# Attention numerators as f32 products, expert offsets read once per routed pass, and a new start order in a six-stage transformer kernel

## The chip, the cores and the metric

One Trainium2 chip, one core of it. The metric is the device time of one launch in microseconds (us). The kernel before took 949.25 us (median of 3 runs, 946.33 to 953.14).

## The reference

x holds 4 sequences of 256 tokens with 256 features each. Six stages are added to it in turn, each of a layer norm of x:

```
x = x + 0.5 * L0_ffn(ln(x))    # 16 experts of width 176, 4 per token, and a shared expert of width 704
x = x + L0_attn(ln(x))         # 16 heads of width 16, causal, q, k and v normalised
x = x + 0.5 * L0_ffn(ln(x))
x = x + 0.5 * L1_ffn(ln(x))    # 32 experts of width 96, up to 8 per token
x = x + L1_attn(ln(x))         # a convolution of 4 taps and a scan
x = x + 0.5 * L1_ffn(ln(x))
```

The attention, which the change touches, is for each head

```
scores = tau * normalised(q) @ normalised(k).T     # above the diagonal: -inf
p = softmax(scores)
out = nu * p @ normalised(v)
```

All of it is f32 in the reference.

## The kernel before

TensorE (PE in the profile) takes f16 here nearly everywhere: an f32 matrix is kept as two f16 matrices, the rounded one (`hi`) and what the rounding left (`lo`), and a product is three matmuls, hi by hi, hi by lo and lo by hi. The split is work for the other engines: ScalarE (ACT) makes most of the `hi` parts, VectorE (DVE) and GpSimd (POOL) subtract for the `lo` parts. Weights come in f32 through a staging ring of 12 slots and are split into `whi` and `wlo`, where they stay.

**Halves and passes.** The 1024 tokens are worked in two halves of 512. The feed-forward work is twelve passes, in the order of `PASSES` (line 59): for stage 0 a shared pass (6 units) and a routed pass (16 units) of the first half, then of the second, the same for stage 2, then four dense passes of 24 units for stages 3 and 5. A unit has a `gate` product, an `up` product, an activation and a `down` product; a routed unit also has a `turn` (transposes of its hidden values, line 1073). A routed unit takes two blocks of 128 slots, each block with one expert.

**Routing.** For a routed pass POOL sends each token's row, as f16 hi and lo, to its slots in `xs_dram` (`send`, line 748, 16 indirect DMAs for each half of a stage). Slots that get no token must be zero, so all of `xs_dram` is cleared once at the start (`blank`, line 631). SyncE (SP) brings the blocks back turned, one transposing DMA of 128 rows for each block (`load_xs`, line 653), into a ring of 3 units. Which expert a block has is known only on the chip: `eoff` holds 31 offsets for each routed pass. TensorE's sequencer reads two of them into registers ahead of every routed gate (line 1018) and works out from them where the weights of each matmul lie (an address operation and a register operation between the matmuls, at lines 1033 and 1087). There are 4 sets of registers, so a gate also waits for the `down` of 3 units earlier (`down_done`).

**Attention.** For each half 16 pairs of heads are worked. A pair has two `scores` (lines 1206 to 1211, four matmuls each), two exponentials on ACT (`p_exp`, f32 into `prob`), the split of both numerators, and `pv` (line 1233): 12 matmuls of a 128 by 128 f16 numerator block, as weights, with 34 columns, of which 16 are v rounded, 16 are what the rounding left, one is ones (for the sum of the softmax) and one is zero. The split of head 0 is on ACT (`p_hi`, line 947) and POOL (`p_lo`, line 773), of head 1 on DVE (lines 1584 and 1587). `v_hi` (line 922, ACT) and `v_lo` (line 1571, DVE) split v. `o_copy` (line 1628, DVE) takes the sums of two pairs out of the accumulator, and `o_add` (from line 1641, DVE) adds the two column halves, divides, and adds to x. Then the layer norm of the next stage runs (`ln_xn`, line 1365 on DVE, turned by line 1124 on PE), its routing logits (line 1141), and the next shared pass.

**Order.** Nothing is scheduled at run time. `make_threads` writes for each engine several lists of pieces, each in the order that the data demands; `ORDER` holds for each engine a string that says how the lists are interleaved ("s2 v2 g2" takes two pieces of list s, two of v, two of g), and `run` issues them. While the routed pass of one half runs, the attention of the other half is woven into it.

**Start.** SP's queue issues, in order: 4 tiles of x, four small DMAs of constants, the other half of x, `blank` (3968 KB), 6 pieces of shared weights, then expert weights in pieces of 304 KB.

Of the kernel before, what the change touches and what calls it, by code (L numbers as in the profile page):

```python
# [6 lines left out]
F16 = mybir.dt.float16  # L7
# [4 lines left out]
ds = bass.ds  # L12
# [18 lines left out]
IA = P  # L31
# [42 lines left out]
def make_threads():  # L74
# [6 lines left out]
    for u in range(UNITS):  # L81
# [10 lines left out]
        put("POOL", "l", "lo", u)  # L92
        put("PE", "g", "up", u)
# [57 lines left out]
    def qk_turn(t):  # L151
# [8 lines left out]
        put("ACT", "V", "v_hi", t)  # L160
        put("DVE", "U", "v_lo", t)

    def attn(h):
# [9 lines left out]
        for m in range(16):  # L173
# [4 lines left out]
            put("ACT", "H", "p_hi", n)  # L178
            put("POOL", "P", "p_lo", n)
            put("DVE", "H", "p_hi", n)  # L180
            put("DVE", "P", "p_lo", n)
# [74 lines left out]
    for h in range(HALVES):  # L256
# [1552 lines left out]
```

## Time and profile before

| | us |
|---|---|
| median of 3 runs | 949.25 (946.33 to 953.14) |
| the profiled execution, its own time | 948.45 |
| its span, first to last instruction | 946.6 |
| TensorE busy | 842.6 (89%) |
| VectorE busy | 705.9 (75%) |
| ScalarE busy | 469.7 (50%) |
| GpSimd busy | 416.6 (44%) |

The busy times of TensorE overlap themselves, since matmuls are pipelined; where it is busy for the whole of a stretch it is at its limit there, and a stretch where it is not has waits in it. PEclk is the granted clock of TensorE, 1.00 for the higher of its two levels. In a list of instructions the bracket at a row's end is the idle time of the engine ahead of it and what ended that idle time. PEld are TensorE's weight loads, PEldq the operations of its sequencer.

### The profile page before, as it was taken

What the parts mean: (1) busy time and instruction counts of PE and PEld (TensorE: products, weight loads), DVE (VectorE), ACT (ScalarE), POOL (GpSimd) and SP (SyncE); (2) the same over time, 40 slices, a digit from 0 to 9 for tenths busy, and PEclk for the clock granted to TensorE, in tenths of its full rate; (3) what the DMA queues carried; (4) which work ended last, traced back from release to release, by engine and by line L of the source; (5) the groups of instructions that cost most, each with busy time, mean ns of one, the idle gap of its engine ahead of it and who ended that gap; (6) DMA issues with size and microseconds to landing.
All of it is one profiled execution on the core that took longest, in us unless ns stands there. A gap on an engine that the chain in (4) does not pass through costs nothing.

```text
span 946.6 us, 20697 instructions
## 1 busy us (share of the span) xinstructions
PE 842.6 (89%) x6872; PEld 553.3 (58%) x6872; DVE 705.9 (75%) x1437; ACT 469.7 (50%) x884; POOL 416.6 (44%) x419
## 2 busy tenths in 40 slices
PE   1887898999658999887889999999998999999997
PEld 1466656777425777646665666655565545666664
DVE  5897536788877988744677798887988878875554
ACT  2867452688614788534676533254423543333332
POOL 3832377324777245387312772322452224423222
PEclk9999998999769999999999999999999999999999
DMA  9988534442222323936696432211111111122222
GB/s 301 376 183 193 141 117 121 115 103 63 73 75 77 76 72 85 285 119 145 165 263 206 123 108 60 67 46 56 45 56 46 59 45 45 56 66 73 68 67 67
DMA packets 123267, 106.62 MB, mean 113 GB/s; under 512 B 75672, under 2 KB 97944, under 8 KB 123168
## 3 DMA queue, kind: packets, MB, share of 16 engines
q1 hardware_dynamic: 117024, 88.51, 33.0%
q0 software_dynamic: 6144, 16.79, 5.7%
q8 instruction: 62, 1.02, 0.4%
q14 instruction: 37, 0.30, 0.1%
HBM read 58.98 MB, written 30.02 MB: 94 GB/s over the span
## 4 chain that ended last, share of the span: by engine, by line
PE 72%; issue 8%; DVE 7%; POOL 5%; DMA 3%; another core or an unknown queue 2%; ACT 2%; SPq 1%; POOLq 0%; DVEq 0%; ACTq 0%
PE ps L1058 28%; PE ps L1105 14%; PE ps L1033 11%; PE ps L1087 6%; PE ps L1249 2%; POOL xs_dram L748 2%; PE ps L1073 2%; DVE wlo L1382 2%; DMA scr<-ws_in 2%; DVE hid L1319 1%; PE ps L1211 1%; PE ps L1206 1%; PE ps L1280 1%; PE ps L1269 1%
## 5 line engine op out<-in xcount | busy, mean ns | idle before, releaser
L720 POOL TENSOR_TENSOR hh<-hid,hh 128x512 f16<-128x512 f32 x120 | 144.9, 1210 | 254.5 <-ACT hh L827 254.1
L1319 DVE SCALAR_TENSOR_TENSOR hid<-gtanh,ps 128x512 f32<-128x512 f32 (+2 forms) x184 | 114.5, 622 | 134.4 <-ACT gtanh L806 106.4
L806 ACT ACTIVATE gtanh<-ps 128x512 f32<-128x512 f32 (+2 forms) x184 | 100.4, 545 | 208.0 <-PE ps L1058 165.2
L1058 PE MATMUL ps<-xhi,whi 128*128 128x512 f16 x480 | 184.6, 385 | 15.2 <-DVE hid L1319 9.4
L1058 PE MATMUL ps<-xlo,whi 128*128 128x512 f16 x480 | 184.7, 385 | 0.0
L1058 PE MATMUL ps<-xhi,wlo 128*128 128x512 f16 x480 | 184.6, 385 | 0.0
L1105 PE MATMUL ps<-whi,hh 128*128 128x256 f16 x960 | 175.3, 273 | 5.1 <-POOL hh L720 5.1
L1033 PE MATMUL ps<-whi,xs_sb 128*128 x992 | 130.8, 245 | 37.3 <-issue 24.6
L1333 DVE SCALAR_TENSOR_TENSOR hid<-hid,ps 128x512 f32<-128x512 f32 (+2 forms) x184 | 114.3, 621 | 38.8 <-PE ps L1058 17.2
L1105 PE MATMUL ps<-wlo,hh 128*128 128x256 f16 x480 | 131.2, 273 | 0.0
L827 ACT ACTIVATE hh<-hid 128x512 f16<-128x512 f32 x120 | 75.2, 627 | 108.9 <-DVE hid L1325 68.3
L1033 PE MATMUL ps<-wlo,xs_sb 128*128 x496 | 118.1, 243 | 0.4 <-issue 0.4
L717 POOL TENSOR_TENSOR hp<-hid,hp 128x352 f16<-128x352 f32 x64 | 59.1, 924 | 122.5 <-ACT hp L817 122.2
L1105 PEld LDWEIGHTS ps<-whi,hh 128*128 128x128 f16 x960 | 94.2, 98 | 32.0 <-POOL hh L720 6.2
L1033 PEld LDWEIGHTS ps<-whi,xs_sb 128*128 128x128 f16 x992 | 70.6, 99 | 60.9 <-issue 49.2
L1058 PEld LDWEIGHTS ps<-xhi,whi 128*128 128x128 f16 x480 | 47.5, 99 | 68.3 <-issue 20.6
L1058 PEld LDWEIGHTS ps<-xhi,wlo 128*128 128x128 f16 x480 | 47.5, 99 | 58.3 <-issue 2.8
L748 POOL DMA_INDIRECT xs_dram<-xr,pos x64 | 65.6, 1025 | 32.3 <-issue 25.9
L763 POOL DMA_INDIRECT back<-ys_dram,pos x64 | 69.6, 1087 | 17.3 <-issue 15.3
L1325 DVE TENSOR_TENSOR hid<-hid,xs_sb 128x512 f32<-128x512 f32 x96 | 71.5, 745 | 5.2 <-DMA xs_sb<-c_dram 2.7
L1087 PE MATMUL ps<-whi,hh 128*128 x372 | 72.7, 275 | 1.4 <-ACT hh L834 1.4
L1058 PEld LDWEIGHTS ps<-xlo,whi 128*128 128x128 f16 x480 | 47.5, 99 | 42.9 <-issue 2.8
(205 smaller groups left out, 1484.8 us busy)
## 6 DMA issues: line engine op xcount, KB each, us to landing
ys_dram<-y_sb SPq DMA_DIRECT2D x60, 256.0 KB
xs_sb<-c_dram SPq DMA_DIRECT2D x64, 192.0 KB
scr<-w_in SPq DMA_DIRECT2D x28, 384.0 KB
scr<-we_in SPq DMA_DIRECT2D x32, 304.0 KB
xs_sb<-c_dram SPq DMA_DIRECT2D x64, 128.0 KB
xs_sb<-c_dram SPq DMA_DIRECT2D x64, 64.0 KB
xs_dram<-y_sb SPq DMA_DIRECT2D x1, 3968.0 KB, 15.1
scr<-ws_in SPq DMA_DIRECT2D x8, 384.0 KB
```

What stands on the lines that cost most here:

```text
L720: pool.tensor_tensor(hlo[:, k, :], hid[:, k % 2, :], hhi[:, k, :], ALU.subtract).then_inc(lo_done, 1)
L748: pool.indirect_dma_start(out=xs_dram, out_offset=bass.IndirectOffsetOnAxis(ap=pos[:, h, j, i:i + 1], axis=0), in_=xr[:, i, :], in_offset= ...
L763: pool.indirect_dma_start(out=back[:, slot, :], out_offset=None, in_=ys_dram[h], in_offset=bass.IndirectOffsetOnAxis(ap=pos[:, h, j, t:t + ...
L806: act.activation(gtanh[:, n % 2, 0:w], ps[:, G_BANK, 0:w], ACT.Tanh, scale=0.5 / W_SCALE)\
L827: act.activation(hhi[:, k, :], hid[:, k % 2, :], ACT.Copy).then_inc(hi_done, 1)
L1033: mm = pe.matmul(ps[:, bank, j * I0:(j + 1) * I0], xs_sb[:, slot + j, a + kc, :], w[:, ds(offset[k + j] + (EXP0 + kc * 2 * I0 + part), I0) ...
L1058: mm = pe.matmul(ps[:, bank, :], w[:, off:off + P], a[:, kc, t0:t0 + HN], start=(i == 0), stop=(i == 3 * KC - 1))
L1087: mm = pe.matmul(ps[:, Y_BANK + m % 2, D * b:D * b + D], hh[0:wide, k, at_h:at_h + P], w[0:wide, ds(offset[2 * (n % REGS) + b] + (EXP0 + 2 ...
L1105: mm = pe.matmul(acc[:, i, :], a[:, k, i * P:(i + 1) * P], w[:, off:off + D], start=(c == 0 and i % 2 == 0 and m == 0), stop=(c == NUM[r] ...
L1319: dve.scalar_tensor_tensor(out=hid[:, k, 0:w], in0=gtanh[:, k, 0:w], scalar=1.0, in1=ps[:, G_BANK, 0:w], op0=ALU.add, op1=ALU.mult).then_i ...
L1325: dve.tensor_tensor(hid[:, n % 2, :], hid[:, n % 2, :], fac[:, m % FRING, :], ALU.mult).then_inc(fac_done, 1)
L1333: dve.scalar_tensor_tensor(out=hid[:, k, 0:w], in0=hid[:, k, 0:w], scalar=scale, in1=ps[:, U_BANK, 0:w], op0=ALU.mult, op1=ALU.mult).then_ ...
```

## The change

It does four things.

1. `pv` multiplies f32 numerators with f32 v. Its matmuls are 6 for a pair in place of 12, with 17 columns (v and ones) in place of 34. The split of the numerators, the split of v and the first addition of `o_add` are gone, and `p_exp` waits for `pv` rather than for the split.
2. A new piece `experts` reads all 31 offsets of a routed pass into 31 registers, with one instruction, inside the last unit of the shared pass ahead of it, between its gate and its up. The address operations stand ahead of a piece's waits, not between its matmuls.
3. At the start the 6 pieces of shared weights, the other half of x and 2 pieces of expert weights stand ahead of `blank`. The four DMAs of constants are issued by ACT.
4. `load_xs` brings the two blocks of a unit with one transposing DMA of 256 rows.

`ORDER` has new strings for all five engines; of a string of PE, as an example, one line:

```diff
-        "s2 v2 g2 s2 g4 d g2 d g2 d g2 d2 g4 d g t g2 t d g2 d t g2 t g d t d g d g2 t g2 d t g2 d t g2 d t g2 v "
```

The rest of the diff, cut to its core:

```diff
+        if u + 1 in [UNIT[r] for r in RT_PASSES]:
+            put("PE", "g", "experts", [UNIT[r] for r in RT_PASSES].index(u + 1))
         put("PE", "g", "up", u)
...
-        put("ACT", "V", "v_hi", t)
-        put("DVE", "U", "v_lo", t)
...
-            put("ACT", "H", "p_hi", n)
-            put("POOL", "P", "p_lo", n)
-            put("DVE", "H", "p_hi", n)
-            put("DVE", "P", "p_lo", n)
             put("PE", "v", "pv", n)
...
     for g in range(NW0):
+        if g == NSH:
+            put("SP", "w", "load_x1", 0)
         put("SP", "w", "load_w0", g)
...
         if g == NSH + 1:
-            put("SP", "b", "blank", 0)
+            put("SP", "w", "blank", 0)
...
-                    for j in range(xs_loads(b)):
-                        rows = slice((2 * b + j) * P, (2 * b + j + 1) * P)
-                        sp_.dma_start_transpose(xs_sb[:, 2 * k + j, :, :], xs_dram[rows, :])\
-                            .then_inc(xs_loaded[k], 16)
+                    w = xs_loads(b)
+                    rows = slice(2 * b * P, (2 * b + w) * P)
+                    sp_.dma_start_transpose(xs_sb[:, k, :, 0:w * P], xs_dram[rows, :]).then_inc(xs_loaded[k], 16)
...
-                        act.wait_ge(p_los[j], m - 1)
+                        act.wait_ge(pv_done, m - 1)
...
                     if name == "gate":
-                        if c == 0:
-                            pe.wait_ge(eoff_ready, q_of(h, s) + 1)
-
-                        pe.wait_ge(down_done, n - REGS + 1)
                         for j in range(xs_loads(c)):
-                            pe.reg_load(at_expert[k + j], eoff[0:1, h, 2 * c + j:2 * c + j + 1])
-                            offset[k + j] = pe.snap(at_expert[k + j], min_val=(2 * c + j) // (HN // P) * EW,
-                                                        max_val=(E0 - 1) * EW)
+                            offset[n, j] = pe.snap(at_expert[2 * c + j], min_val=(2 * c + j) // (HN // P) * EW,
+                                                   max_val=(E0 - 1) * EW)
+                    part = 0 if name == "gate" else I0
+
+                    def weights(j, kc, w):
+                        return w[:, ds(offset[n, j] + (EXP0 + kc * 2 * I0 + part), I0)]
+
+                    for j in range(xs_loads(c)):
+                        for kc in range(KC):
+                            pe.lower_ap(weights(j, kc, whi))
+                            pe.lower_ap(weights(j, kc, wlo))
...
+                elif name == "experts":
+                    pe.wait_ge(eoff_ready, n + 1)
+                    pe.load(at_expert, eoff[0:1, n % 2, :])
...
                 elif name == "pv":
-                    pe.wait_ge(p_los[0], n + 1)
-                    pe.wait_ge(p_los[1], n + 1)
-                    pe.wait_ge(v_los, n // 8 * 2 + 2)
+                    pe.wait_ge(p_exped, 2 * n + 2)
+                    pe.wait_ge(v_scaled, n // 8 * 2 + 2)
...
-                            terms = [(a, kb) for kb in range(qb + 1) for a in (phi, plo)]
-                            for m, (a, kb) in enumerate(terms):
+                            for kb in range(qb + 1):
                                 col = qb * P if kb == 0 else T
-                                mm = pe.matmul(ps[:, S2, o:o + VW], a[:, n % 2, j, col:col + P],
-                                               vaug[:, 2 * b + kb, head, :], start=(m == 0), stop=(m == len(terms) - 1))
+                                mm = pe.matmul(ps[:, S2, o:o + VW], prob[:, n % 2, j, col:col + P],
+                                               vaug[:, 2 * b + kb, head, :], start=(kb == 0), stop=(kb == qb))
...
-                    dve.tensor_tensor(o, osum[:, :, at_heads, 0:HD + 1], osum[:, :, at_heads, HD + 1:VW], ALU.add)\
-                        .then_inc(o_step, 1)
```

**Where instructions move.** On PE, at the first routed gate of stage 0, the kernel before has this (`eoff` are the offsets, `whi` and `wlo` the weights, `xs_sb` a block's turned rows, `hh` the hidden values of the shared unit ahead):

```order
L1105 MATMUL ps<-whi,hh 128x256
L1018 TENSOR_LOAD eoff x2
L1033 ISA
L1033 MATMUL ps<-whi,xs_sb 128x176 x2
L1033 REGISTER_ALU
L1033 MATMUL ps<-wlo,xs_sb 128x176
```

The changed kernel has this at the same gate:

```order
L1092 MATMUL ps<-whi,hh 128x256
L986 ISA
L995 ISA
L996 ISA
L1010 MATMUL ps<-whi,xs_sb 128x176 x2
L1010 MATMUL ps<-wlo,xs_sb 128x176
```

The two loads ahead of the gate are gone, and so is what stood between its matmuls; the address operations stand together ahead of it. The load stands once, earlier, inside the last shared unit:

```order
L1034 MATMUL ps<-xlo,whi 128x512
L1034 MATMUL ps<-xhi,wlo 128x512
L1040 TENSOR_LOAD eoff
L1034 MATMUL ps<-xhi,whi 128x512
L1034 MATMUL ps<-xlo,whi 128x512
```

Behind it in PE's queue stand the rest of the shared pass's products. On PE, at the end of the first half's attention, before (`scr` are queries, keys, numerators; `xn` is the normed x of stage 2; `rwhi` the router's weights):

```order
L1206 MATMUL ps<-scr 128x256
L1208 MATMUL ps<-scr 128x128
L1211 MATMUL ps<-hide,ident 128x128 x2
L1124 MATMUL ps<-const,xn 128x128 x4
L1233 MATMUL ps<-scr 128x34 x24
L1124 MATMUL ps<-const,xn 128x128 x4
L1141 MATMUL ps<-rwhi,xhi 128x32
```

and with the change:

```order
L1193 MATMUL ps<-scr 128x256
L1195 MATMUL ps<-scr 128x128
L1198 MATMUL ps<-hide,ident 128x128 x2
L1218 MATMUL ps<-scr 128x17 x12
L1111 MATMUL ps<-const,xn 128x128 x8
L1128 MATMUL ps<-rwhi,xhi 128x32
```

Both parts of stage 2's transposes now stand behind the last `pv`. Behind the last routed `down` of the first stage stand 8 `pv` and 12 `scores` in place of 6 and 7. On SP, at the start, before:

```order
L618 DMA x<-x_in 128x4x256
L631 DMA xs_dram<-y_sb 128x31x512
L626 DMA scr<-ws_in 128x768 x6
L628 DMA scr<-we_in 128x608 x20
L653 DMA_TRANSPOSE xs_sb<-xs_dram 128x4x128 x6
```

and with the change:

```order
L607 DMA scr<-ws_in 128x768 x6
L611 DMA x<-x_in 128x4x256
L609 DMA scr<-we_in 128x608 x2
L614 DMA xs_dram<-y_sb 128x31x512
L609 DMA scr<-we_in 128x608 x25
L636 DMA_TRANSPOSE xs_sb<-xs_dram 128x4x256 x3
```

The clearing stands behind nine transfers that it stood ahead of, and the first turning loads behind 27 pieces of expert weights in place of 20.

## Rows read from the trace of the kernel before

**Rows 1.** Busy time by stretches, all engines; after the counts PEclk, DMA share, GB/s.

```profile
0.00:50.00 50.00, 26.28 (x162) 14.14 (x163) 35.88 (x87) 27.48 (x47) 27.59 (x39) 0.97 0.91 321
...
200.00:250.00 50.00, 45.70 (x596) 34.29 (x595) 42.98 (x92) 42.37 (x92) 23.63 (x25) 0.99 0.28 76
250.00:300.00 50.00, 30.67 (x218) 17.16 (x216) 40.51 (x120) 13.55 (x24) 37.87 (x40) 0.71 0.24 77
300.00:350.00 50.00, 45.07 (x498) 33.26 (x498) 43.33 (x85) 37.79 (x73) 18.16 (x18) 1.00 0.32 73
...
450.00:500.00 50.00, 42.67 (x471) 33.83 (x470) 35.46 (x86) 34.66 (x70) 14.21 (x17) 0.97 0.84 210
500.00:941.00 441.00, 436.69 (x2731) 258.31 (x2730) 341.88 (x590) 172.68 (x292) 166.40 (x150) 1.00 0.22 71
```

**Rows 2.** The waits of PE: what waited for what, us in total, times, longest.

```profile
PE ps L1033 <- issue: 25.0, 35, 2.9
PE ps L1124 <- DVE xn L1365: 16.6, 3, 8.7
...
PE ps L1033 <- DVE hid L1319: 9.0, 8, 3.4
...
PE ps L1233 <- DVE scr L1587: 4.0, 2, 2.2
```

**Rows 3.** Timeline of PE, 86 to 92 us, a routed gate, down, up; start, length, instruction.

```profile
86.86 0.24 PE L1033 MATMUL ps<-wlo,xs_sb 128*128 x1
87.91 0.32 PE L1033 MATMUL ps<-whi,xs_sb 128*128 x2 [0.81 <-issue]
...
89.12 0.28 PE L1087 MATMUL ps<-whi,hh 128*128 x1
...
90.59 0.32 PE L1033 MATMUL ps<-whi,xs_sb 128*128 x2
...
91.43 0.24 PE L1033 MATMUL ps<-wlo,xs_sb 128*128 x1
```

**Rows 4.** Line 1018, all its instructions: count, duration ns min/median/max, first and last start.

```profile
L1018 PEldq TENSOR_LOAD <-eoff x124: 294/302/921, 52.6 to 499.1; - x124
```

**Rows 5.** Timeline of PE, one `pv` near 246 us and what follows it.

```profile
245.81 0.45 PE L1233 MATMUL ps<-scr 128*128 128x34 f16 x12 [0.43 <-issue]
246.20 0.28 PE L1206 MATMUL ps<-scr 64*128 64x256 f16 x1
```

**Rows 6.** Weight loads of three lines: count, duration ns min/median/max, first and last start.

```profile
L1233 PEld LDWEIGHTS ps<-scr x384: 95/96/152, 210.8 to 377.3; 128*128 128x128 f16 x192
...
L1124 PEld LDWEIGHTS ps<-const,xn x96: 138/141/231, 6.5 to 827.4; 128*128 128x128 f32 x96
...
L1269 PEld LDWEIGHTS ps<-scr x16: 181/182/184, 666.1 to 798.4; 8*128 8x128 f32 x16
```

**Rows 7.** Timeline of PE's weight loads at 666 us, one f32 product of line 1269.

```profile
666.10 0.29 PEld L1269 LDWEIGHTS ps<-scr 8*128 8x128 f32 x2 [0.42 <-issue]
```

**Rows 8.** Groups by line and form: count, busy us, mean ns, idle before; one removed operation.

```profile
L1587 DVE TENSOR_TENSOR scr<-scr 128x384 f16<-128x384 f32 x32 | 20.1, 632 | 0.6
```

**Rows 9.** The page, DMA issues: the clearing, KB and us to landing.

```profile
xs_dram<-y_sb SPq DMA_DIRECT2D x1, 3968.0 KB, 15.1
```

**Rows 10.** Timeline of SP's queue, the issue of the clearing and the first turning loads.

```profile
4.98 0.51 SPq L631 DMA_DIRECT2D xs_dram<-y_sb  x1
...
48.33 7.86 SPq L653 DMA_TRANSPOSE xs_sb<-xs_dram  x6
```

**Rows 11.** Timeline of POOL, the first indirect send.

```profile
21.10 1.25 POOL L748 DMA_INDIRECT xs_dram<-xr,pos  x1 [5.76 <-issue]
```

**Rows 12.** Timeline of PE: the first shared product, the first routed one, stage 2's transposes.

```profile
22.88 0.58 PE L1058 MATMUL ps<-xhi,whi 128*128 128x512 f16 x1 [5.61 <-DVE wlo L1382]
...
54.47 0.32 PE L1033 MATMUL ps<-whi,xs_sb 128*128 x2
...
264.84 1.09 PE L1124 MATMUL ps<-const,xn 128*128 128x128 f32 x4 [8.68 <-DVE xn L1365]
```

More of the change, by code:

```diff
@@ L514, in build @@
         s_ready, p_exped = sem("s_ready"), sem("p_exped")
-        p_his = [sem(f"p_his{j}") for j in range(2)]
-        p_los = [sem(f"p_los{j}") for j in range(2)]
         pv_done, o_copied, o_step = sem("pv_done"), sem("o_copied"), sem("o_step")
@@ L551, in xs_count @@
         def xs_count(r, b):
-            return sum(xs_loads(c) for p in RT_PASSES if p < r for c in range(b % XRING, NRT, XRING)) \
-                + sum(xs_loads(c) for c in range(b % XRING, b + 1, XRING))
+            return sum(ring_count(b % XRING, XRING, NRT) for p in RT_PASSES if p < r) + b // XRING + 1
         def xs_loads(c):
@@ L793, in _ @@
         def _(act):
+            act.dma_start(const[:, 0:P], const_in[:, 0:P]).then_inc(consts_loaded, 16)
+            act.dma_start(const[:, P:P + NBLK], const_in[:, 2 * P:2 * P + NBLK]).then_inc(consts_loaded, 16)
+            act.dma_start(tri, const_in[:, P:2 * P]).then_inc(consts_loaded, 16)
+            act.dma_start(rw[:, :], rw_in).then_inc(consts_loaded, 16)
             act.wait_ge(consts_loaded, 64)
@@ L919, in piece @@
                     ins.then_inc(qk_his, 1)
-                elif name == "v_hi":
-                    act.wait_ge(v_scaled, n + 1)
-                    act.activation(vaug[:, n % 4, :, 0:HD], raw[n % 4][:, 2 * D:3 * D].rearrange("p (h d) -> p h d", d=HD),
-                                   ACT.Copy).then_inc(v_his, 1)
                 elif name == "q_copy":
@@ L936, in piece @@
                     if m >= 2:
-                        act.wait_ge(p_los[j], m - 1)
+                        act.wait_ge(pv_done, m - 1)
                     act.activation(prob[:, m % 2, j, :], ps[:, S0 + j, 0:T + P], ACT.Exp, bias=ntau[:, :])\
                         .then_inc(p_exped, 1)
-                elif name == "p_hi":
-                    act.wait_ge(p_exped, 2 * n + 1)
-                    if n >= 2:
-                        act.wait_ge(pv_done, n - 1)
-                    act.activation(phi[:, n % 2, 0, :], prob[:, n % 2, 0, :], ACT.Copy).then_inc(p_his[0], 1)
                 elif name == "x_pad":
@@ L996, in _ @@
             pe.wait_ge(pool_consts, 4)
-            at_expert = [pe.alloc_register(f"at_expert{k}") for k in range(2 * REGS)]
-            offset = [None] * (2 * REGS)
+            at_expert = [pe.alloc_register(f"at_expert{k}") for k in range(NBLK)]
+            offset = {}
             def wait_shared(j):
@@ L1024, in piece @@
                         pe.wait_ge(xs_loaded[c % XRING], 16 * xs_count(r, c))
-                        bank, part, done = G_BANK, 0, gate_ready
+                        bank, done = G_BANK, gate_ready
                     else:
                         pe.wait_ge(h_ready, n)
-                        bank, part, done = U_BANK, I0, up_ready
+                        bank, done = U_BANK, up_ready
                     for j in range(xs_loads(c)):
@@ L1032, in piece @@
                             for w, a in ((whi, 0), (whi, KC), (wlo, 0)):
-                                mm = pe.matmul(ps[:, bank, j * I0:(j + 1) * I0], xs_sb[:, slot + j, a + kc, :],
-                                               w[:, ds(offset[k + j] + (EXP0 + kc * 2 * I0 + part), I0)],
-                                               start=(i == 0), stop=(i == 3 * KC - 1))
+                                mm = pe.matmul(ps[:, bank, j * I0:(j + 1) * I0], xs_sb[:, slot, a + kc, j * P:j * P + P],
+                                               weights(j, kc, w), start=(i == 0), stop=(i == 3 * KC - 1))
                                 i += 1
@@ L1077, in piece, with weights @@
                     m, k = BLOCK[r] + c, n % 4
+                    def weights(b, w, wide, at):
+                        return w[0:wide, ds(offset[n, b] + (EXP0 + 2 * KC * I0 + at), D)]
+                    for b in range(xs_loads(c)):
+                        for wide, at in ((IA, 0), (P, D)):
+                            pe.lower_ap(weights(b, whi, wide, at))
+                            pe.lower_ap(weights(b, wlo, wide, at))
                     pe.wait_ge(hT_done, m + 1)
@@ L1087, in piece @@
                             mm = pe.matmul(ps[:, Y_BANK + m % 2, D * b:D * b + D], hh[0:wide, k, at_h:at_h + P],
-                                           w[0:wide, ds(offset[2 * (n % REGS) + b] + (EXP0 + 2 * KC * I0 + at), D)],
+                                           weights(b, w, wide, at),
                                            start=(i == 0), stop=(i == 4))
```

57 lines of the change are left out of this document (14 added, 43 removed), and 93 rows, old and new, of the table ORDER.

## The prediction

> **What bounds the kernel now.** I read the stretches first, then the waits of TensorE (PE), then its timeline in a routed pass and around one `pv`. From 500 us on PE is busy 436.69 of 441 us [rows 1]: the dense passes run at its limit, nothing of the change lies there, and I expect nothing there. What can move lies ahead of 500 us. In the attention stretches PE is busy 45.70 and 45.07 of 50 us, beside VectorE (DVE) with 42.98 and 43.33 [rows 1]: PE is the bound, DVE is close behind. Between them lies the end of the first half's attention, where PE is busy 30.67 of 50 us at a granted clock of 0.71. The last routed pass has 42.67 of 50. In the list of waits [rows 2] the largest is not for an engine: routed products (line 1033) stood 25.0 us, 35 times, for nothing that the profile shows, which it calls issue. Three waits of the layer norm's transposes follow with 16.6, then 9.0 on DVE's `hid`, and 4.0 of `pv` on DVE's split.
>
> **Register loads.** Two loads of 302 ns each run in PE's sequencer ahead of a routed gate [rows 4], 124 in all. The timeline shows what that costs [rows 3]. The product from 90.59 to 91.43 has eleven steps in 0.84 us, 0.076 us for each matmul. Ahead of the gate at 87.91 the last matmul began at 86.86: 1.05 us where 0.076 would do, a loss of 0.97. The list counts 0.81 there, since it takes the modelled end of a matmul. So each of the 35 times is worth 0.16 more than listed: 25.0 + 35 x 0.16 = 30.6 us. The product that follows is slow too: from 87.91 to the next work at 89.12 are 1.21 us, against 12 x 0.076 = 0.92, as the sequencer has run out of lead and now feeds an address operation or a register operation between the matmuls. That is 0.29 in the worst case, 35 x 0.29 = 10 us at most; I take 6. With the change nothing but address operations stands ahead of the gate, and they can run while the matmuls queued before them do. What is late next is the activation chain: in the last routed pass DVE has 35.46 and ScalarE (ACT) 34.66 of 50 us [rows 1], some 70%; units shorter by a fifth would put them near 88%, close but not over. I take nine tenths of 30.6, with the 6: **-33.6 us**. Bounds: 0, if another wait takes the place of each, and -41.
>
> **The one load for a pass.** Four loads of 31 values. The trace has no load of more than one value. From below it costs nothing, being read while queued matmuls run. From above each value costs what a load costs now: 31 x 0.302 = 9.4 us, four times 37 us. The nearest row is a gate's stop of 0.97 us for two loads; I take 0.9 each, **+3.6**. It waits for `eoff`; behind it in PE's queue stand the up and the downs of the shared pass, and all that follows. The offsets are made near the sends, which begin at 21.10 us [rows 11], long before the last shared unit, so that this wait should be over.
>
> The Trainium skill, page "Runtime: NRT & Kernel Launch", section "Instruction fetch mechanics", says of register loads from device memory that they take some 200 ns a register even in bulk. By that figure the four loads would be an estimated 25 us; here the offsets lie on the chip, and no row shows a bulk load, so the agreement is open.
>
> **The f32 products.** A `pv` now takes from 245.81 to 246.20, 0.39 us for 12 matmuls [rows 5], 0.0325 each. The changed one has 6 f32 matmuls. The trace's f32 product at 666.10 shows two weight loads for one product [rows 7], so 12 passes again, with 17 columns in place of 34. What a pass costs is the load. Loads of 128 columns take 96 ns in f16, 141 in f32 in the transposes of line 1124, and 182 in f32 in the products of line 1269 [rows 6]. The two of line 1269 together take 0.29 us [rows 7], so the second began 0.29 - 0.18 = 0.11 after the first. Bounds: no dearer than now (0); 0.0325 + 0.045 = 0.078 if only the longer load of line 1124 counts, 12 x 0.078 - 0.39 = 0.55 for a `pv`, 32 of them, +17 us; and 0.182, loads end to end, 2.18 - 0.39 = 1.79, +57 us. I take 0.11, the row of the same kind of product: 12 x 0.11 - 0.39 = 0.93, times 32 is **+30 us**. PE is the bound there, so it stands on the path.
>
> **The split removed.** DVE loses 20.1 us of line 1587 [rows 8] and more like it, ACT and POOL theirs. On the path lie the 4.0 us of `pv` on line 1587, and a part of the 9.0 on `hid` [rows 2], which DVE delivers late where it is over 42 of 50 us busy. I take 4.0 + 4.0, **-8**; bounds -4 and -17, the latter with more of the layer-norm waits.
>
> **The start.** Ahead of the clearing now stand 6 x 384 + 512 + 2 x 304 KB = 3.4 MB, of which 0.5 MB stood there before. 2.9 MB at 321 GB/s [rows 1] are 9 us. The clearing was issued at 4.98 and took 15.1 [rows 9, 10], to 20.1; with constants off SP's queue it now lands near 28. Sends and turning loads follow from it as before: loads at 48.33, 28.2 us after the landing, and the first routed product 6.1 us later, at 54.47 [rows 12]. Less about 1.3 us for one loading instruction in place of two (six issues took 7.86 [rows 10]), the first routed product comes near 61, 6.5 us later. Against it the first shared product, at 22.88 [rows 12] behind weights that queued behind the clearing, starts some 9 us sooner; that alone brings nothing, as the routed pass waits for the sends. But expert weights, not later than before in the same stream, are split when the routed pass begins, and its first units, which now share engines with the splitting, run freer: I take -5. Net **+1.5**, bounds -6 and +9. Fewer turning loads elsewhere: 0, as the ring of three units covers them; a few us if it doesn't.
>
> **The end of the attention.** Behind the last routed `down` now stand 8 `pv` and 12 `scores` in place of 6 and 7, and all 8 transposes behind the last `pv`. Their work is in the sum; what is added is a longer bare chain from the last `pv` to the layer norm, of which 8.68 us stand at 264.84 now [rows 12]. I take **+3**, bounds -4 and +10, and **-1** for the shorter `o_add`.
>
> **Sum.** 30 - 33.6 + 3.6 - 8 + 1.5 + 3 - 1 = -4.5. The profiled execution's own time is 948.45, so 943.95; the median of the runs lies 0.8 above, which makes 944.75: **945 us**.
>
> **Rivals.**
> *f32 is cheap.* If a pass costs 0.078 or less, the +30 is 17 or nothing, and the time 932 down to 915, middle 924. For it speaks the 141 ns of line 1124, also 128 columns by 128 rows of f32 [rows 6]; against it the 0.11 between the loads of a real product. Chance 0.22.
> *f32 loads decide, slower.* If a load and the matmul behind it don't overlap, a pass costs about half of the pair of loads, 0.29 / 2 = 0.145: 12 x 0.145 - 0.39 = 1.35, times 32 is 43, +13 over my sum: 958. In the bare end of the first half, where the clock is at 0.71 over 50 us [rows 1], the 8 `pv` of 1.74 us run in part at the lower level, about half of 14 us more: near 964. It decides from 0.145 a pass up; below 0.12 it is nothing. For it speaks that 182 ns is nearly twice the f16 load; against, that loads of line 1269 started 0.11 apart. Chance 0.17.
> *The register time doesn't come back.* Gates then stand on ACT and DVE in place of the loads, and half of the 33.6 returns: 962. For it speaks the 9.0 on `hid`, in the same lines; against, the 70% of the last pass. Chance 0.13.
> *The bulk load is paid by the value.* 37 in place of 3.6: 978. Only the 302 ns for one value speaks for it, and nothing against but that it is one instruction. By the skill's 200 ns, named above, it would be an estimated 966. Chance 0.08.
>
> **How the numbers follow.** My forecast has 0.40. A measurement of this kernel tells about 1% from no change, 9.5 us: faster is under 940, slower over 959. The forecast, with some 8 us to either side, gives 0.15 faster, 0.21 same, 0.04 slower. Cheap f32 is faster, 0.22. Dear f32 (958 to 964) gives 0.05 same, 0.12 slower; the register rival 0.01 faster, 0.05 same, 0.07 slower; the bulk load 0.01 same, 0.07 slower. Together 0.38, 0.32, 0.30. The range of 920 to 966 leaves out the cheapest f32 and the bulk load paid by the value, some 0.16 with the edges. The forecast's own range is 936 to 954.
>
> **What would show it.** Right: no issue waits left on the routed gates; `pv` at about 1.3 us, its loads 0.11 apart; the first routed product near 61 us, and the stretch beyond the last routed pass as long as now. Wrong: a gap of several us at the four bulk loads; a `pv` well under 1 us or over 1.7; routed gates that stand as long as before on `hid` or on ACT; a last routed pass no shorter than now.

## The result and the profile after

The changed kernel took 962.66 us (median of 10 runs, 959.82 to 966.38), the kernel before 947.62 (10 runs, 945.83 to 953.14): a ratio of 1.0152, 95% interval 1.0126 to 1.0177. The medians are 15 us apart, to the slower side, where 945 was forecast. The profiled execution has a span of 965.3 us (946.6 before) and a mean granted clock of 0.952 (0.974 before). With a lower level of half the higher one, that makes some 92 us at the lower level in place of some 50. The page's busy times:

```profile
PE 876.0 (91%) x6872; PEld 605.0 (63%) x6872; DVE 665.8 (69%) x1356; ACT 455.1 (47%) x844; POOL 384.7 (40%) x387
```

TensorE (PE) is busy 33 us more than before, VectorE (DVE) 40 us less. The change did move work as it says, onto the engine that was already the bound. The waits of PE after the change (what waited for what, us in total, times, longest):

```profile
PE ps L1092 <- POOL hh L702: 24.4, 5, 20.7
PE ps L1111 <- DVE xn L1350: 19.7, 4, 8.4
PE ps L1034 <- issue: 10.4, 3, 4.9
PE ps L1034 <- DVE hid L1304: 6.4, 8, 1.8
```

They answer to [rows 2]. The 25.0 us of issue on the routed products are gone from the list. New are 20.7 us for POOL near the start, and three stops of the shared products (line 1034) for issue, of 4.9, 4.7 and 0.8 us, each at the end of a bulk load. In the routed pass where a gate stood 0.97 us too long [rows 3], the gates now run through; timeline of PE (start, length, instruction):

```profile
85.70 0.24 PE L1010 MATMUL ps<-wlo,xs_sb 128*128 x1
85.77 0.27 PE L1074 MATMUL ps<-whi,hh 128*128 x1
...
86.86 0.50 PE L1052 MATMUL ps<-ident,hp 128*128 128x128 f16 x6
87.20 0.32 PE L1010 MATMUL ps<-whi,xs_sb 128*128 x2
```

Up, down, turn and the next gate follow without a gap. One `pv` while the clock is at its higher level, and one in the end of the first half's attention:

```profile
203.01 1.46 PE L1218 MATMUL ps<-scr 128*128 128x17 f32 x12
204.32 0.31 PE L1010 MATMUL ps<-whi,xs_sb 128*128 x2
...
252.61 2.69 PE L1218 MATMUL ps<-scr 128*128 128x17 f32 x12
255.23 0.39 PE L1193 MATMUL ps<-scr 64*128 64x256 f16 x1
```

The first takes 1.31 us, 0.109 for each of 12 passes, as the prediction had it from the spacing of two weight loads [rows 7]; the second, at the lower level, 2.62. Added up from their starts in the trace, the 32 `pv` take 52.4 us of PE in place of 12.0: 24 of them 1.26 to 1.44 us each, and the 8 behind the last routed `down` of stage 0 together 20.1, where 8 x 1.31 would be 10.5. The busy times by stretches, as in [rows 1]:

```profile
200.00:250.00 50.00, 50.00 (x494) 42.09 (x491) 22.07 (x54) 32.67 (x68) 11.36 (x14) 0.92 0.29 78
250.00:300.00 50.00, 39.37 (x233) 27.37 (x233) 28.77 (x93) 14.84 (x26) 21.45 (x25) 0.67 0.15 46
...
350.00:400.00 50.00, 50.00 (x542) 44.21 (x542) 19.38 (x51) 30.55 (x63) 8.72 (x12) 1.00 0.39 83
450.00:500.00 50.00, 47.61 (x556) 43.38 (x555) 39.38 (x76) 34.58 (x71) 28.80 (x29) 0.96 0.84 196
```

In the attention PE is busy 50.00 of 50 us and DVE 22.07 or 19.38, where PE was near 45 and DVE near 43: in these stretches DVE now waits for PE. The bare end of the attention, behind the last routed `down`, is in these two stretches:

```profile
236.00:242.00 6.00, 6.00 (x58) 4.67 (x55) 1.77 (x6) 4.75 (x11) 0.52 (x1) 1.00 0.27 89
242.00:283.00 41.00, 33.00 (x187) 26.30 (x188) 15.97 (x46) 9.31 (x16) 18.22 (x21) 0.50 0.16 48
```

The granted clock is at the lower level for all 41 us, though PE was busy for all of the 6 us ahead of them. From the last routed `down` to the next shared gate pass 40.8 us; before it was 24.8. The changed kernel:

```profile
240.82 0.27 PE L1074 MATMUL ps<-whi,hh 128*128 x1
...
281.65 0.63 PE L1034 MATMUL ps<-xhi,whi 128*128 128x512 f16 x1
```

The kernel before:

```profile
243.76 0.27 PE L1087 MATMUL ps<-whi,hh 128*128 x1
...
268.55 0.59 PE L1058 MATMUL ps<-xhi,whi 128*128 128x512 f16 x1
```

The bulk loads are in the profile by their line (count, duration ns min/median/max), and the stop that the second one makes is in PE's timeline:

```profile
L1040 PEldq TENSOR_LOAD <-eoff x4: 2910/5184/7353, 57.2 to 441.4; - x4
```

```profile
143.19 0.38 PE L1034 MATMUL ps<-xlo,whi 128*128 128x512 f16 x1
143.41 0.38 PE L1034 MATMUL ps<-xhi,wlo 128*128 128x512 f16 x1
148.69 0.58 PE L1034 MATMUL ps<-xhi,whi 128*128 128x512 f16 x1 [4.90 <-issue]
149.07 0.63 PE L1034 MATMUL ps<-xlo,whi 128*128 128x512 f16 x1
149.50 0.63 PE L1034 MATMUL ps<-xhi,wlo 128*128 128x512 f16 x1
```

In order they took 3.0, 7.3, 2.9 and 7.4 us; the long ones are those of the second half. Behind the stop the matmuls are 0.43 us apart, not 0.22: the clock fell, and is at its lower level from 146.5 to 153.3. The start, on POOL and on PE:

```profile
22.05 1.15 POOL L702 TENSOR_TENSOR hh<-hid,hh 128x512 f16<-128x512 f32 x1 [13.25 <-ACT hh L809]
27.58 1.25 POOL L730 DMA_INDIRECT xs_dram<-xr,pos  x1 [4.38 <-issue]
...
33.47 7.97 POOL L730 DMA_INDIRECT xs_dram<-xr,pos  x1 [0.30 <-issue]
...
50.39 2.28 POOL L702 TENSOR_TENSOR hh<-hid,hh 128x512 f16<-128x512 f32 x2
```

```profile
15.39 0.59 PE L1034 MATMUL ps<-xhi,whi 128*128 128x512 f16 x1
...
64.36 0.32 PE L1010 MATMUL ps<-whi,xs_sb 128*128 x2
```

The first shared product comes at 15.39 in place of 22.88, the first send at 27.58 in place of 21.10 [rows 11], one send took 7.97 us, and the first routed product comes at 64.36 in place of 54.47 [rows 12].

The stages behind the routed passes, where the forecast had nothing, are slower too. These are the stretches from the first dense gate to the end, first the kernel before, then the changed one:

```profile
502.20:946.60 444.40, 435.33 (x2712) 256.93 (x2709) 341.17 (x589) 170.47 (x287) 165.54 (x149) 1.00 0.22 70
```

```profile
511.90:965.30 453.40, 438.25 (x2702) 255.87 (x2699) 346.70 (x593) 172.24 (x290) 162.44 (x150) 0.99 0.23 71
```

PE has 10 products fewer there, and stands for 15.2 us in place of 9.1.

The length of the routed passes, first gate to last, of the second half's shared passes, first gate to the first routed one, and of the dense passes with stage 4, first dense gate to the end, in us from the traces (the right-hand kernels are experiments below):

| | before | changed | registers alone | registers, aligned | the same and pair loads | start alone |
|---|---|---|---|---|---|---|
| routed, stage 0, first half | 66.7 | 51.3 | 61.8 | 60.2 | 54.4 | 68.2 |
| routed, stage 0, second half | 83.3 | 78.2 | 74.2 | 77.0 | 75.4 | 82.5 |
| routed, stage 2, first half | 85.3 | 87.4 | 80.5 | 81.7 | 81.1 | 85.2 |
| routed, stage 2, second half | 68.9 | 58.2 | 57.2 | 60.2 | 56.0 | 66.8 |
| shared, stage 0, second half | 25.4 | 33.9 | 33.0 | 25.8 | 26.2 | 25.8 |
| shared, stage 2, second half | 29.4 | 29.5 | 38.3 | 31.4 | 31.5 | 29.6 |
| stages 3 to 5, to the end | 444.5 | 453.4 | 444.9 | 444.9 | 444.2 | 444.5 |

### The profile page after: what moved, and what is told of

It reads as the page before. It is cut to its first block, busy times and chain, and to the rows that moved or that the text cites. A ratio compares the mean times of both kernels' runs of the same rounds, so it can differ in the third digit from the quotient of the medians.

```text
span 965.3 us, 19236 instructions
## 1 busy us (share of the span) xinstructions
PE 876.0 (91%) x6872; PEld 605.0 (63%) x6872; DVE 665.8 (69%) x1356; ACT 455.1 (47%) x844; POOL 384.7 (40%) x387
## 4 chain that ended last, share of the span: by engine, by line
PE 54%; issue 5%; POOL 3%; DVE 2%; DMA 2%; ACT 2%; SPq 1%; another core or an unknown queue 1%; POOLq 0%; DVEq 0%; ACTq 0%
PE ps L1034 25%; PE ps L1092 13%; PE ps L1010 4%; PE ps L1234 2%; PE ps L1218 2%; PE ps L1074 2%; POOL xs_dram L730 1%; DMA ys_dram<-y_sb 1%; PE ps L1265 1%; PE ps L1254 1%; POOL back L745 1%; PE ps L1244 1%; PE ps L1111 1%; POOL hh L702 1%; DMA xs_sb<-xs_dram 1%
## 5 line engine op out<-in xcount | busy, mean ns | idle before, releaser
L702 POOL TENSOR_TENSOR hh<-hid,hh 128x512 f16<-128x512 f32 x120 | 142.7, 1192 | 281.2 <-ACT hh L809 280.8
L1092 PE MATMUL ps<-whi,hh 128*128 128x256 f16 x960 | 178.6, 276 | 24.4 <-POOL hh L702 24.4
L1010 PE MATMUL ps<-whi,xs_sb 128*128 x992 | 122.9, 241 | 2.8 <-DVE hid L1304 2.1
L1010 PE MATMUL ps<-wlo,xs_sb 128*128 x496 | 115.2, 241 | 0.0
L1010 PEld LDWEIGHTS ps<-whi,xs_sb 128*128 128x128 f16 x992 | 86.9, 99 | 6.2 <-issue 2.2
L730 POOL DMA_INDIRECT xs_dram<-xr,pos x64 | 71.5, 1117 | 27.3 <-issue 23.3
```

What stands on the lines that cost most here:

```text
L702: pool.tensor_tensor(hlo[:, k, :], hid[:, k % 2, :], hhi[:, k, :], ALU.subtract).then_inc(lo_done, 1)
L730: pool.indirect_dma_start(out=xs_dram, out_offset=bass.IndirectOffsetOnAxis(ap=pos[:, h, j, i:i + 1], axis=0), in_=xr[:, i, :], in_offset= ...
L1010: mm = pe.matmul(ps[:, bank, j * I0:(j + 1) * I0], xs_sb[:, slot, a + kc, j * P:j * P + P], weights(j, kc, w), start=(i == 0), stop=(i == ...
L1092: mm = pe.matmul(acc[:, i, :], a[:, k, i * P:(i + 1) * P], w[:, off:off + D], start=(c == 0 and i % 2 == 0 and m == 0), stop=(c == NUM[r] ...
```

## The experiments

Each ratio is to the kernel before, run on the same chip. "Changed" and "before" say from which kernel an edit starts.

**1. The price of f32 in the changed kernel.**

```diff
-        vaug = carve(4 * HEADS * VW).rearrange("p (t h c) -> p t h c", t=4, c=VW)
+        vaug = carve(4 * HEADS * VW).bitcast(F16)[:, 0:4 * HEADS * VW].rearrange("p (t h c) -> p t h c", t=4, c=VW)
...
-        prob = prob.rearrange("p (b h c) -> p b h c", b=2, h=2)
+        prob = prob[:, 0:768].bitcast(F16).rearrange("p (b h c) -> p b h c", b=2, h=2)
```

> The changed kernel with numerators and v kept in f16 alone (the part that rounding leaves is left out of the product), everything else as it is: 6 matmuls of 17 columns in f16 for a pair of heads in place of 6 in f32. Theory (the f32 weight loads cost what the trace shows, and stand on the path): a pv goes from 1.31 us to 0.15 to 0.3, 32 of them give 32 to 37 us back, and some 5 to 10 more in the bare end of the first half's attention if the granted clock stays up there: 963 becomes 918 to 931. Rival (the loss comes from the new order and the start, the products run beside other waits): under 12 us, 951 or more.

931.68 us, ratio 0.9793 (0.9747 to 0.9839), against 1.0152: 0.0359 of some 950 us, or 34 us. A `pv` of six f16 matmuls in its timeline:

```profile
205.85 0.30 PE L1218 MATMUL ps<-scr 128*128 128x17 f16 x6
```

The f32 products with all that hangs on them cost 34 us in this order, against f16 products that leave the `lo` parts out. The rival falls. The bare end of the attention, in the same order, now takes 27.5 us in place of 40.8:

```profile
236.25 0.27 PE L1074 MATMUL ps<-whi,hh 128*128 x1
...
263.78 0.63 PE L1034 MATMUL ps<-xhi,whi 128*128 128x512 f16 x1
```

So of the 16 us that the bare end grew by, 13.3 go with the f32 products. The dense stages, at 452.5 us, are no faster for it.

**2. The f32 products alone, on the kernel before.** The pieces of the split stay in the order and do nothing; the numerators have four buffers, since the old order runs further ahead.

```diff
-                            terms = [(a, kb) for kb in range(qb + 1) for a in (phi, plo)]
-                            for m, (a, kb) in enumerate(terms):
+                            for kb in range(qb + 1):
...
+                                mm = pe.matmul(ps[:, S2, o:o + VW], prob[:, n % 4, j, col:col + P],
+                                               vaug[:, 2 * b + kb, head, :], start=(kb == 0), stop=(kb == qb))
```

> The kernel before with the f32 products alone: no split of numerators and v, 6 f32 matmuls for a pair, 4 buffers for the numerators, in the order of before (the places of the split are empty). Theory: 30 us of PE time on the path, less 6 to 10 for waits on the split that go, and some us more where the clock is low at the end of the first half's attention: 948 becomes 968 to 985. Rival (PE had room there, and the relief of the other engines pays for it): 940 to 955.

984.7 us, ratio 1.0317 (1.0242 to 1.0393): 30 us slower. In the attention of the first half:

```profile
200.00:250.00 50.00, 49.79 (x468) 40.37 (x467) 18.62 (x46) 29.60 (x61) 6.24 (x7) 0.86 0.24 63
```

DVE fell from 42.98 to 18.62 of 50 us, POOL from 23.63 to 6.24, and PE is full. The 32 `pv` take 52.6 us of PE in this trace, 40.6 more than before, some of them at the lower clock again. The profiled execution's span is 39.0 us longer (985.6), the ratio says 30, and 23 to 37 with its interval. By these numbers the split gave back anything from 2 to 18 us; the runs don't settle it.

**3. What sets the price of a pass.** Both with aligned offsets (experiment 5), timed once (952.42 and 973.35 us). First v with 34 columns, the added ones all 1:

```diff
-                                mm = pe.matmul(ps[:, S2, o:o + VW], prob[:, n % 2, j, col:col + P],
+                                mm = pe.matmul(ps[:, S2, o:o + 2 * VW], prob[:, n % 2, j, col:col + P],
...
```

> The changed kernel with aligned offsets and v widened to 34 columns with ones that nothing uses: twice the columns through each f32 pass. If the load sets the price of a pass: a pv of 1.31 to 1.36 as before. If load and matmul follow one another, at some 0.85 ns for a column in f32: 12 x 17 x 0.85 ns = 0.17 more, 1.48.

```profile
201.21 1.48 PE L1218 MATMUL ps<-scr 128*128 128x34 f32 x12
202.53 0.32 PE L1010 MATMUL ps<-whi,xs_sb 128*128 x2
```

1.32 us with 34 columns, 1.31 with 17: up to 34 the columns cost nothing. What is left is the load, which no run shows by itself. The Trainium skill says (page "TensorE: Matmul & The Clock Gate", section "Weight-path perf modes — Fast Weight Load (FWL) and DoubleRow") that the fast load of weights is on for 128 weights unless they are FP32. The trace agrees: 0.109 us a pass for f32 against 0.0325 for f16 [rows 5]. Second, for the second block of keys, 64 columns of numerators as weights in place of 128, which leaves half of those queries without that block's part:

```diff
-                                mm = pe.matmul(ps[:, S2, o:o + VW], prob[:, n % 2, j, col:col + P],
+                                m = P // 2 if kb else P
+                                mm = pe.matmul(ps[0:m, S2, o:o + VW], prob[:, n % 2, j, col:col + m],
...
```

> The changed kernel with aligned offsets, where 4 of the 12 passes of a pv (those of the second block of keys) load 64 columns of numerators as weights in place of 128; half of those queries lack that block's part. If the load of 128 columns is what a pass costs (0.109 us): those passes near 0.055, a pv 1.31 goes to 1.09. If a pass costs 0.109 whatever is loaded: 1.31 as before. The long window of lower clock stays either way.

```profile
198.85 1.56 PE L1219 MATMUL ps<-scr 128*128 128x17 f32 x12
200.35 0.33 PE L1010 MATMUL ps<-whi,xs_sb 128*128 x2
```

1.50 us, longer than 1.31. By the starts in the trace, a second pass of 64 columns followed its first by 0.079 us where 128 columns take 0.112, but the first one began 0.194 after the pass of 128 ahead of it. Neither expectation holds: mixing the two widths cost more than the narrower load gave, and the test doesn't settle what a column of the load costs.

**4. The start.** First, on the changed kernel, the clearing back to the front:

```diff
-        if g == NSH:
+        if g == 0:
             put("SP", "w", "load_x1", 0)
+            put("SP", "w", "blank", 0)
         put("SP", "w", "load_w0", g)
...
-        if g == NSH + 1:
-            put("SP", "w", "blank", 0)
```

> The changed kernel with the clearing and the other half of x ahead of the shared weights again. Theory (the routed pass is held by the sends, and these by the clearing): the first send goes from 27.6 to about 21 us, the first routed product from 64.4 to about 58, the time from 963 to 955 to 959. Rival (the shared pass, now 7 us later, holds the routed one): first routed product at 62 or later, time within 2 us of 963.

976.67 us, ratio 1.0261 (1.0211 to 1.0312): 10 us slower than the change, a miss on both sides. POOL's timeline tells why:

```profile
33.72 1.15 POOL L701 TENSOR_TENSOR hh<-hid,hh 128x512 f16<-128x512 f32 x1 [25.27 <-ACT hh L808]
37.03 1.25 POOL L729 DMA_INDIRECT xs_dram<-xr,pos  x1 [2.16 <-DVE pos L1425]
```

POOL's new order has the first subtraction of the shared pass ahead of the sends. With the weights late, the sends stood behind it until 37.03. The new order of POOL needs the new order of SP; undoing one alone measures something else. So the same on the kernel before, whose POOL sends first:

```diff
-        "b w26 l3 w3 l w3 l w3 l w3 l y w2 l w y l y l y l y l y2 l y l y l2 y7 l6 y l y l y l y l y l2 y2 l y l "
+        "w28 l3 w3 l w3 l w3 l w3 l y w2 l w y l y l y l y l y2 l y l y l2 y7 l6 y l y l y l y l y l2 y2 l y l "
```

with `load_x1` ahead of the first expert piece, `blank` behind the second, and the constants from ACT, as in the change.

> The kernel before with the start alone changed on SP's queue: shared weights, the other half of x and two expert pieces ahead of the clearing, constants from ACT; the other engines' order as before (POOL's sends ahead of its first subtraction). Theory (the routed pass follows the sends, these the clearing, and the earlier shared pass is no gain by itself): first send 6 us later, ratio 1.004 to 1.009. Rival (the shared weights were what held the start): 0.985 to 0.996.

957.52 us, ratio 1.0075 (1.0049 to 1.01): 7 us slower. The first send came at 27.84 and the first routed product at 60.30, as the arithmetic of the clearing said; the routed pass behind it took 68.2 us, no less than the 66.7 of before.

```profile
27.84 1.47 POOL L745 DMA_INDIRECT xs_dram<-xr,pos  x1 [6.84 <-issue]
```

```profile
60.30 0.32 PE L1034 MATMUL ps<-whi,xs_sb 128*128 x2
```

Last, the largest wait of the changed kernel. Aligned offsets, POOL's first sends one at a time:

```diff
-        "A2 l x3 l2 x l2 A l8 A l6 x l x l2 x l x l2 c l c l c2 l2 c A l c2 l c l2 A l11 A c5 A c A c2 A x l x l "
+        "A2 l x l x l x l x l A l8 A l6 x l x l2 x l x l2 c l c l c2 l2 c A l c2 l c l2 A l11 A c5 A c A c2 A x l x l "
```

> The changed kernel with aligned offsets (1.0029 to before) and POOL's first sends one at a time: a subtraction of the shared pass stands between each four indirect DMAs, so that PE no longer waits 20.7 us for them. Theory (that wait costs nothing, since the routed pass follows the sends): the wait falls below 8 us, the lower clock from 33 to 54 us goes, the first routed product stays within 2 us of 63.8, time within 3 us of the aligned kernel, ratio 1.000 to 1.006. Rival (the shared pass held the start): first routed product at 58 or earlier, 0.990 to 0.997.

955.79 us, ratio 1.0049 (1.0021 to 1.0076), against 1.0029 (0.9993 to 1.0064) without it.

```profile
PE ps L1092 <- POOL hh L702: 12.5, 7, 4.9
```

```profile
65.06 0.31 PE L1010 MATMUL ps<-whi,xs_sb 128*128 x2 [1.45 <-DMA xs_sb<-xs_dram]
```

The wait of 20.7 us is broken up, the lower clock ended at 47 us, not 54, and the first routed product still waits for the turning load, at 65. The list's largest wait cost nothing that the two intervals show: the routed pass follows the sends.

**5. The registers.** First the alignment, on the changed kernel:

```diff
-        eoff = sb("eoff", [P, HALVES, NBLK], I32)
+        eoff = sb("eoff", [P, HALVES, NBLK + 1], I32)
...
```

> The changed kernel with 32 in place of 31 columns for each half in the array of offsets, so that the second half's 31 values begin at byte 128 and not at 124. In the trace the bulk loads took 2.9, 7.3, 2.9 and 7.4 us, the long ones for the second half. Theory (the long ones come from the odd start in memory): all four near 2.9 us, the two stops of 4.8 us at the second half's passes nearly gone, and with them two stretches of lower clock: 963 becomes 948 to 955. Rival (the second half's loads are long for what runs beside them, or for waiting): loads of 7.3 as before, 961 to 965.

955.47 us, ratio 1.0029 (0.9993 to 1.0064), against 1.0152: some 12 us. The loads:

```profile
L1040 PEldq TENSOR_LOAD <-eoff x4: 2614/2772/2977, 56.7 to 436.7; - x4
```

None is long, and the second half's shared passes take 27.0 and 23.1 us in place of 33.9 and 29.5. Two other starts, with 33 and with 34 columns, timed once (963.15 and 967.82 us):

> The changed kernel with 33 columns of offsets for each half (scratch 32 words shorter, which nothing uses): the second half's values begin at byte 132. If 8 bytes are the step that matters (132 is not a multiple, 124 neither): 7.3 us for the second half's loads again. If the long loads came from 124 alone, or from a boundary that the values cross: 2.6 to 3.0.

> The changed kernel with 34 columns for each half: the second half begins at byte 136, a multiple of 8 and of no more. If 8 bytes are the step: 2.6 to 3.0 us. If it is 16 or more: 7.3 us, or something between.

```profile
L1040 PEldq TENSOR_LOAD <-eoff x4: 2915/5190/7343, 56.7 to 437.5; - x4
```

```profile
L1040 PEldq TENSOR_LOAD <-eoff x4: 2790/5120/7370, 58.9 to 441.7; - x4
```

Bytes 124, 132 and 136 give 7.3 us, byte 128 gives 2.6: 8 bytes are not the step, it is 16 or more. The first half's offsets, from byte 0, load in 2.8 to 3.0 in all three. Then the registers alone, on the kernel before, with the address operations as in the change and the load inside the last shared unit:

```diff
+                    if name == "up" and n + 1 in [UNIT[p] for p in RT_PASSES]:
+                        q = [UNIT[p] for p in RT_PASSES].index(n + 1)
+                        pe.wait_ge(eoff_ready, q + 1)
+                        pe.load(at_expert, eoff[0:1, q % 2, :])
...
```

> The kernel before with the registers alone changed: one load of 31 values inside the last unit of each shared pass, the address operations ahead of each piece, nothing between the matmuls; order, start, f16 split and turning loads as before. Theory (the sequencer bound the routed passes, and the bulk load of the second half, at 7.3 us, stands still for some 5 us twice): the routed passes shorten by 5 to 15 us each, 25 to 40 together, less 8 to 16 for the stops and the lower clock behind them: ratio to before 0.965 to 0.982. Rival (the freed time turns into waits on the activation chain, and only the new order could use it): 0.99 to 1.00.

941.85 us, ratio 0.9903 (0.9867 to 0.9938): 9 us faster, at the lower edge of the rival's range. The table above parts it: the four routed passes gain 4.9 + 9.1 + 4.8 + 11.7 = 30.5 us, and the second half's shared passes lose 7.6 + 8.9. In the list of waits:

```profile
PE ps L1066 <- issue: 11.2, 3, 5.5
PE ps L1081 <- POOL hp L717: 7.9, 6, 2.6
```

The first row has the two stops. The second is the activation chain, which holds the `turn`; before it stood at

```profile
PE ps L1073 <- POOL hp L717: 1.3, 2, 1.1
```

The same with the aligned offsets:

> The kernel before with the registers changed and the second half's offsets at byte 128, turning loads as before. It parts the 0.018 between the kernels with the registers alone (0.9903) and with alignment and pair loads (0.9722). If alignment is all of it: 0.972. By the traces, the second half's shared passes lost 6.8 us each to the long loads and the lower clock behind them, and the first routed pass 7.4 us without the pair loads: then 0.975 to 0.982.

934.79 us, ratio 0.982 (0.9769 to 0.9871): 17 us faster, 12 to 22 with the interval. By the middle values that is 0.0083 for the alignment, as the traces had it, and 0.0098 left for the pair loads. With both stops gone the four routed passes are 25.0 us shorter than before, not 30.5, and PE's waits for `hp` are 9.0 us.

**6. The pair loads, and the best version.** Alone on the kernel before, with the edit of `load_xs` as in the change:

> The kernel before with one turning load for a pair and nothing else changed. Theory (the pair loads only pay once the sequencer no longer bounds the routed pass): 0.996 to 1.002. Rival (they free the queue for the weights in the first routed pass by themselves): 0.985 to 0.995.

944.72 us, ratio 0.9948 (0.9918 to 0.9978): the rival is nearer. With registers and alignment:

> The kernel before with the registers changed, the second half's offsets at byte 128, and one turning load for a pair; order, start and f16 split as before. Theory: as with the registers alone, without the two long loads: four loads of 2.6 to 3 us, 8 to 14 us under it, ratio 0.955 to 0.972; the pair loads give nothing, since the ring of three units covers them. Rival (waits on the activation chain): 0.985 or more.

922.9 us, ratio 0.9722 (0.9672 to 0.9772). That the pair loads give nothing was a miss: they shorten the first routed pass from 60.2 to 54.4 us. This kernel keeps the order, the start and the f16 products of before and is faster than both, by 2.8% and by 4.2% (0.9722 / 1.0152 = 0.958). With the new start as well:

> The last kernel with the new start order on SP's queue too: all the change but the f32 products and the new orders, with the offsets aligned. Theory: 4 to 9 us above the last kernel, as the clearing comes later and the sends with it. Rival (the routed pass now runs fast enough that early weights pay): 2 us or more below it.

926.86 us, ratio 0.974 (0.9703 to 0.9777): 4 us more by the medians, which the two intervals don't part. With aligned offsets, it has all of the change but the f32 products and the new orders, and its stages 3 to 5 take 444.9 us.

## Why the prediction was wrong

The forecast was -4.5 us, the measurement +15. Alone on the kernel before, the parts measure: f32 products +30, registers -9, start +7, pair loads -5, together +23. The intervals of the four, added as squares, make about 9 us either way, so what the new order is worth in sum can't be told from that. In the dense stages the traces show what it costs.

*The dense stages, 0.* The sentence "nothing of the change lies there, and I expect nothing there" failed: they take 8.9 us more (444.5 to 453.4). Every trace with the old strings of `ORDER` has 444 to 445 us there, with the f32 products, the registers, the start or the pair loads changed, and every trace with the new strings 452 to 456. A PE that is busy for 436.69 of 441 us has nothing to gain from a new order, but it can lose. Which piece of the strings does it was not tried. The prediction's own sign, a stretch beyond the last routed pass as long as now, did not come.

*Register loads, -33.6.* Right in cause, too large in size for the kernel before. The issue waits are gone, and the routed passes of the kernel with the registers alone are 30.5 us shorter, or 25.0 with aligned offsets. But the kernel with aligned offsets, where the long loads are gone, gains 17 us in all (12 to 22). The activation chain took a part of the place, as the register rival had it: PE's waits for POOL's `hp` went from 1.3 to 9.0 us. In the changed kernel that wait is 1.4, and what the registers give in the new order was not measured. The loads and the address operations were not parted either.

*The one load for a pass, +3.6.* This step failed most plainly. "The nearest row is a gate's stop of 0.97 us for two loads; I take 0.9 each" took a load of 31 values for one of two. The loads of the first half took 3.0 and 2.9 us, hidden but for 0.8. Those of the second half took 7.3 and 7.4, of which 4.9 and 4.7 stood open, and the clock fell to its lower level at both. With the aligned start the two shared passes are 6.9 and 6.4 us shorter and the kernel 12: the long loads cost some 12 where 3.6 was entered. The rival "paid by the value" had a load of 9.4 us and four of them open, 37 together, and was given 0.08. No run varied the number of values, so whether a load is paid by the value is open; the start of the operand, which no rival named, decides between 2.6 and 7.3. By the Trainium skill's figure of some 200 ns a register (page "Runtime: NRT & Kernel Launch", section "Instruction fetch mechanics"), which is for loads from device memory, a load of 31 would take an estimated 6.2 us. The trace has 7.3 unaligned and 2.6 to 3.0 aligned, so the measurement decides.

*The f32 products, +30.* Right in price at the higher clock (0.109 us a pass, forecast 0.11), wrong in sum: PE does 40.4 us more of `pv`. The 8 `pv` of the bare end run nearly all at the lower clock and take 20.1 us, 9.6 more than 8 x 1.31. The prediction counted the lower clock there for its slower rival, and left it out of its own sum. In time, +30 was measured alone (23 to 37), and 34 in the changed kernel against f16 products without the `lo` parts.

*The split removed, -8.* Not settled. Where PE is full, what DVE saves is idle time of DVE, and relief was priced from PE's waits of before. But PE's own work grew by 40.6 us in the kernel with the f32 products alone, and the kernel by 30 to 39, so that from 2 to some 10 us may have come back, more at the edge of the interval.

*The start, +1.5.* The +6.5 was right in kind (+5.8 in the kernel with the start alone, +9.9 in the changed one, where a send of 7.97 us comes on top). The -5 for first units that run freer was not: that pass took 68.2 us, not less than 66.7, and with registers and pair loads changed as well 54.0 against 54.4. Start alone: +7.

*Fewer turning loads, 0.* Wrong: -5 alone, in the second halves (the pass of 83.3 us took 79.9, that of 68.9 took 64.8); with the registers changed it lay in the first pass and the last. What in them the second load held up was not tried.

*The end of the attention, +3.* The term itself was near. The bare end is 16 us longer, 13.3 of them with the f32 products (experiment 1) and 2.7 with the new order. The 13.3 are the `pv` and the clock of the item above: the lower level stayed for 41 us. In the f16 kernel of experiment 1 it stayed there for 27 us. What holds the clock down was not tried by itself. The -1 for the shorter `o_add` was not measured.

The slower rival on f32 loads needed 0.145 us a pass and got 0.109; that its 964 lies near the measured 962.66 is luck, though its remark on the clock came true. The register rival's 962 lies as near, and doesn't show its mechanism in the changed kernel, where PE hardly waits for `hp`. The forecast fell by its small terms: a stretch entered at nothing, savings entered near their full size, and new costs that no row showed entered near their lower end.

## What to carry to other kernels

A new order changes every stage that it orders, so compare the stages that should stay the same as well; here they lost 9 us. Price an operation at the clock of the place where it will stand: 8 of 32 `pv` cost nearly twice the others. Relief of an engine counts only where the bound waits for it. A one-time operation that no row shows, such as a bulk load into registers, deserves an early run by itself, and its operand an aligned start. Test the parts of a joint change alone on the old kernel: here registers with aligned offsets and pair loads gave 2.8%, and the f32 products and the start took back more.

## What the runs showed of the hardware

A register load of 31 values by PE's sequencer took 2.6 to 3.2 us from bytes 0 and 128 of the array's row and 7.3 to 7.4 from bytes 124, 132 and 136; a load of one value 0.302. An f32 matmul with 128 columns of weights took two passes of 0.109 to 0.112 us at the higher clock, the same for 17 and for 34 columns, and of 0.214 at the lower one. Passes of 64 and 128 columns of f32 weights in turn took longer than passes of 128 alone, 1.50 against 1.31 us for 12. The granted clock fell to its lower level for 41 us although PE was busy for all of the 6 us ahead of the fall, and for 33.00 of the 41.
